# The last second-layer product ahead of the broadcasts of maximum and sum, in an attention and block-convolution kernel

**Trace summary.** The page is one execution under the profiler, slowest core; times in us unless marked ns, Lnnn a source line. Parts: engine busy times, 40 slices in busy tenths (PEclk is TensorE's granted clock), DMA queues, the critical chain, the costliest instruction groups (busy, mean ns, idle before and its releaser), DMA issues.

```text
span 2105.6 us, 31713 instructions
## 1 busy us (share of the span) xinstructions
PE 2048.8 (97%) x8908; PEld 1553.3 (74%) x8908; DVE 1827.8 (87%) x2397; ACT 1774.0 (84%) x2622; POOL 1711.1 (81%) x959
## 2 busy tenths in 40 slices
PE   8999999999999999999999999999999999999997
PEld 7877777777777777777777777777777776777764
DVE  3378889888888888888988898888898999999997
ACT  4477889888889888889888888888888888888886
POOL 3378888988889888889887789888889888888884
PEclk9999999999999999999999999999999999999999
DMA  5212332324553334443456432344454422222212
GB/s 185 81 56 93 130 138 88 120 77 150 197 192 107 111 117 150 158 145 106 145 184 204 159 126 99 102 158 149 163 171 160 152 70 70 70 70 70 70 42 98
DMA packets 130661, 259.51 MB, mean 123 GB/s; under 512 B 15024, under 2 KB 34480, under 8 KB 124208
## 3 DMA queue, kind: packets, MB, share of 16 engines
q1 hardware_dynamic: 130608, 258.80, 37.1%
HBM read 134.22 MB, written 124.52 MB: 123 GB/s over the span
## 4 chain that ended last, share of the span: by engine, by line
PE 71%; DVE 12%; issue 9%; ACT 5%; DMA 2%; POOL 1%; SPq 1%; ACTq 0%; DVEq 0%; POOLq 0%
PE s_ps L479 8%; PE s_ps L480 8%; PE s_ps L481 8%; PE pv_ps L530 7%; PE pv_ps L479 6%; PE pv_ps L480 6%; PE pv_ps L481 6%; DVE sum_sb L1049 4%; PE w_ps L510 4%; PE w_ps L479 3%; PE w_ps L481 3%; PE w_ps L480 3%; DVE max_sb L1026 3%; DVE even_lo L1041 3%; PE s_ps L552 1%
## 5 line engine op out<-in xcount | busy, mean ns | idle before, releaser
L928 POOL TENSOR_TENSOR s_sb<-s_sb,max_all 128x1024 f32<-128x1024 f32 x474 | 1136.0, 2418 | 0.0
L1026 DVE TENSOR_TENSOR max_sb<-s_ps,max_sb 128x1024 f32<-128x1024 f32 x480 | 583.1, 1215 | 36.7 <-ACT s_sb L744 30.2
L744 ACT ACTIVATE s_sb<-s_ps 128x1024 f32<-128x1024 f32 x512 | 526.2, 1028 | 91.0 <-PE s_ps L481 38.3
L1049 DVE TENSOR_TENSOR sum_sb<-p_ps,sum_sb 128x512 f32<-128x512 f32 x736 | 499.2, 678 | 0.0
L479 PE MATMUL s_ps<-q_hi,k_lo 128*128 128x512 f32 x1024 | 487.0, 476 | 10.2 <-DVE max_sb L1023 5.3
L775 ACT ACTIVATE p_ps<-s_sb 128x512 f32<-128x512 f32 x768 | 435.7, 592 | 1.7 <-DVE sum_sb L1049 1.7
L481 PE MATMUL s_ps<-q_hi,k_hi 128*128 128x512 f32 x1024 | 402.7, 393 | 0.0
L480 PE MATMUL s_ps<-q_lo,k_hi 128*128 128x512 f32 x1024 | 402.5, 393 | 0.0
L1041 DVE TENSOR_TENSOR even_lo<-p_ps,even_hi 128x512 fp32r<-128x512 f32 x512 | 348.7, 681 | 59.5 <-ACT p_ps L775 59.4
L914 POOL TENSOR_TENSOR rsum_all<-odd_nat,rsum_all 128x512 f32<-128x512 f32 x224 | 294.9, 1316 | 106.8 <-ACT odd_nat L779 106.8
L479 PEld LDWEIGHTS s_ps<-q_hi,k_lo 128*128 128x128 f32 x1024 | 192.6, 188 | 109.4 <-issue 36.2
(11 more groups left out here) (175 smaller groups left out, 3191.7 us busy)
## 6 DMA issues: line engine op xcount, KB each, us to landing
x_raw<-in_x_dram SPq DMA_DIRECT2D x128, 256.0 KB, 5.4
xs_hi_scratch<-xs_hi SPq DMA_DIRECT2D x24, 1024.0 KB, 4.4
xs_lo_scratch<-xs_lo SPq DMA_DIRECT2D x24, 1024.0 KB, 7.2
xs_hi<-xs_hi_scratch SPq DMA_DIRECT2D x92, 256.0 KB, 4.9
xs_lo<-xs_lo_scratch SPq DMA_DIRECT2D x92, 256.0 KB, 5.8
out_dram<-x_raw SPq DMA_DIRECT2D x62, 256.0 KB, 3.5
q_hi_scratch<-stage_hi SPq DMA_DIRECT2D x31, 256.0 KB, 2.2
q_lo_scratch<-stage_lo SPq DMA_DIRECT2D x31, 256.0 KB, 2.6
```

The source lines that it names most:

```text
L744: act.activation(s_sb[:, p, :, :], s_ps[:, p % 2, :, :], ACT.Copy).then_inc(s_saved, 1)
L928: pool.tensor_tensor(s_sb[:, p, :, :], s_sb[:, p, :, :], max_all[:, None, :].broadcast_to([P, 2, QC]), ALU.subtract)\
L1026: dve.tensor_tensor(max_sb[:, :, :], s_ps[:, p % 2, :, :], max_sb[:, :, :], ALU.max)\
L1049: dve.tensor_tensor(sum_sb[:, :], p_ps[:, i % 2, :], sum_sb[:, :], ALU.add)\
```

**Old kernel.**

| what | value |
|---|---|
| median of 3 runs | 2107.99 us (2106.16 to 2109.5) |
| profiled execution, its own time | 2107.38 us |
| its span | 2105.6 us |
| TensorE matmuls busy | 2048.8 us, 97% |
| VectorE busy | 1827.8 us, 87% |
| ScalarE busy | 1774.0 us, 84% |
| GpSimd busy | 1711.1 us, 81% |
| DMA, mean over the span | 123 GB/s |
| GpSimd's wait for the copy of the maximum | 209.0 us, 32 times |

**Task.**

```python
q = einsum('oc,bcn->bon', wq, xf) + bq[:, None]      # 128 x 4096 per image; k and v alike
energy = einsum('bci,bcj->bij', q, k)
attn = softmax(energy, axis=-1)
out = einsum('bcj,bij->bci', v, attn)
out = einsum('oc,bcn->bon', wo, out) + bo[:, None]
x = out.reshape(b, c, h, w) + x                      # layer 0

xr = transpose(x, (0, 2, 3, 1)).reshape(B, H, W, 4, 128)
out = einsum('bhwij,ijk->bhwik', xr, wc)
return gelu(x + out, approximate=False)              # layer 1
```

**Modification.** On TensorE the third product goes ahead of the maximum's transposes and the fourth ahead of its broadcast, and with that ahead of the sum's broadcast too. On ScalarE all four GELUs go ahead of the copy of the maximum. The conditions `if ahead` go away since this function always runs with it set.

```diff
@@ TensorE, end of period(g) @@
                     layer2(1, raw, y_ps[1])
-                if ahead:
-                    max_transpose(g + 1)
                 if y:
                     pe.wait_ge(xy_loaded[2], 16 * g if raw else xy_count(g - 1))
                     layer2(2, raw, y_ps[2])
-                if ahead:
-                    max_broadcast(g + 1)
-                sum_broadcast(g)
+                max_transpose(g + 1)
                 if y:
                     pe.wait_ge(xy_loaded[3], 16 * g if raw else xy_count(g - 1))
                     pe.wait_ge(y_saved, START + CT * (g - 1) + 1)
                     layer2(3, raw, y_ps[3])
+                max_broadcast(g + 1)
+                sum_broadcast(g)
                 if ahead:
                     values(LAST, g)
@@ ScalarE, end of period(g) @@
                 if y:
-                    for c in range(CT - 1):
+                    for c in range(CT):
                         layer2(c, g - 1, y_buf[c], y_ps[c], not project)
                 max_copy(g + 1)
-                if y:
-                    layer2(CT - 1, g - 1, y_buf[CT - 1], y_ps[CT - 1], not project)
                 act.activation(warm[:, :], ones[:, :], ACT.Exp)
```

**Effect.** The edit cost 0.62% of the run time.

The changed kernel took 2119.99 us (median of 4 runs, 2118.38 to 2123.19), the kernel before beside it 2107.43 us. The ratio is 1.0062, with a 95% interval of 1.0049 to 1.0075: slower by 0.6%. The profiled span went from 2105.6 to 2117.9 us, 12.3 us more.

The account below looks back on a forecast made before the run. TensorE, busy 97% of the span around a boundary, was taken to be bounded by when it may issue, so only waits could move; 31 boundaries times 0.3 us gave +9 us: 2117 us, range 2105 to 2126.

Parts of the forecast that it names:

- The second block of scores waits for the reciprocal: At a period boundary: the reciprocal ends at 1013.54 instead of 1012.29, so this block starts at 1013.6 instead of 1012.89.
- The first product with the values comes 0.33 us later: At a period boundary, after the second block of scores: this product, formerly at 1014.67, starts about 0.33 us later.
- Little is taken back, since TensorE is full behind it: Behind the first product with the values: TensorE is full, so little of the roughly 0.33 us delay is recovered.
- The copy of the maximum comes about 1.1 us later, behind the last GELU: On ScalarE at a boundary: the copy, ended at 1008.90 before, follows the last GELU, about 1.1 us later.
- GpSimd's lag is absorbed in the period: On GpSimd: subtractions come about 1.1 us later with the copy of the maximum, a lag expected to be absorbed.
- The transposes gain at most 0.1 us: On TensorE: the maximum's transposes come one product later, behind the fold of the maximum, gaining at most 0.1 us per boundary.
- All the idle time ahead of the transposes, 17.6 us, goes: Faster case: reciprocal's delay hidden, 17.6 us idle in 28 places goes, 2090 us; faster by over 0.2% given 0.12.
- 31 times 0.3 us: The forecast's sum: 31 boundaries each losing 0.3 us, +9 us in all, giving 2117 us.

**Why the time was forecast right and the reason was not.**

**What was forecast.** 2117 us, from one cause: the fourth product ahead of the broadcasts makes the sum's broadcast and so the 3.36 us reciprocal later, the second block of scores waits for it, each boundary loses about 0.3 us, and little is given back. The kernel took 2119.99 us. Direction and size were right; the chain that was named carries only a small part.

**The main cause, in two parts.** First, with the fourth product ahead of the broadcasts, the copy of the maximum, on which GpSimd's whole run of subtractions hangs, starts 7.10 us behind the first product of the boundary instead of 5.92. From that copy to the next first product the changed kernel needs 56.47 us, and nothing tried on the reciprocal moved this number. The kernel before took 57.52 us there, so it had 1.05 us in hand, which the change used up: the copy is 1.18 us later, 1.05 us recovered, 0.13 us lost per ordinary period (63.44 to 63.58 us). In periods 1 to 8, where a second-layer product is longer, it is 1.55 against 1.19, a loss of 0.36; in the last periods, without projections, 1.03 against 1.25, a gain of 0.22. In sum about 4.4 us. The chain can be followed one step further. From the copy to ScalarE's exponential of pair 9, which waits for GpSimd's subtractions, it is 34.2 us in both kernels; from that exponential to the next first product it is 23.3 us before and 22.3 us in the changed kernel. So GpSimd's run had slack before and has none now.

Second, there are four boundaries where keys and values for the next image are reloaded. In three of them the fourth product now comes before its input has landed (waits of 2.06, 1.47 and 2.05 us, against one of 0.33 us before), and in the other it waits 0.4 us for the first GELU, which frees its bank: 6.5 us in the traces, of which about 1.4 us are a drop of TensorE's clock behind the first of these waits (last section). With the old order at these four boundaries alone the kernel took 2114.9 us instead of 2120.0. Of the 12.3 us of span, 4.4 and 6.5 are these two parts, 1.2 lie in front of the first boundary and vary as much between kernels that are alike there, and 0.3 behind the last.

| kernel | first product to copy | copy to next first product | ordinary period | time, us |
|---|---|---|---|---|
| before | 5.92 | 57.52 | 63.44 | 2107.4 |
| changed | 7.10 | 56.47 | 63.58 | 2120.0 |
| changed, reciprocal replaced by a copy of 0.69 us | 7.11 | 56.48 | 63.58 | 2112.3 |
| changed, sum's broadcast ahead of the fourth product | 7.88 | 56.46 | 64.34 | 2135.6 |
| changed, reciprocal replaced by a copy, GpSimd's last remainder of x made behind the subtraction of pair 9 | 7.11 | 56.29 | 63.40 | 2109.1 |

(Medians over boundaries 9 to 13 and 16 to 21; all in us. Each column is a median of its own. Where the reciprocal is a copy, the division by the sum is left out.)

**Step by step.**

- "The second block of scores waits for the reciprocal": true. From the first block to the second it took 2.63 us instead of 1.78, 0.85 us against the 0.71 forecast.
- "The first product with the values comes 0.33 us later": true behind the first product, 12.64 us instead of 12.29.
- "Little is taken back, since TensorE is full behind it": the step that failed. 0.23 us of it came back by the next boundary (50.93 us instead of 51.16). And the whole wait could be removed without any gain: with the reciprocal replaced by a copy of 0.69 us the product came 0.4 us earlier and the ordinary period was the same to 0.01 us. From the copy of the maximum at boundary 0 to the one at boundary 30 it took 1861.8 us before, 1872.7 us in the changed kernel and 1872.6 us with the short reciprocal. With the sum's broadcast moved ahead of the fourth product nothing waited for the reciprocal, and the kernel took 2135.6 us, 15.6 us more than the changed one. The reciprocal is a real path only at the end, where the last one is waited for: behind the last copy of the maximum a short one takes 3.7 us off the kernel before and 5.2 us off the changed one, and the change itself made this stretch only 0.3 us longer.
- "The copy of the maximum comes about 1.1 us later, behind the last GELU": the size is right, 1.18 us, the reason is not. The copy waits for TensorE's broadcast of the maximum: with the last GELU put back behind it, it still started 7.10 us behind the first product.
- "GpSimd's lag is absorbed in the period": the second failed step, and the one that carries the ordinary boundaries. GpSimd works without a pause from the copy to beyond pair 9, 34 us of subtractions, remainders and sums, so a copy that is 1.2 us later is a pair 9 that is 1.2 us later: ScalarE waited 1.66 us there instead of 0.65. With one remainder of 1.3 us taken out of GpSimd's way, on top of the short reciprocal, the period fell by 0.18 us where projections run and by nothing where none do. That, and the 23.3 us behind pair 9 that came back with it, show that GpSimd's chain binds at pair 9. What sets the 63.40 us once it does not is not shown, nor is what binds in the last periods, beyond that it starts at the copy: from there to the next first product it is 49.40 us in the changed kernel and in all that were made from it, and 50.65 us in the kernel before.
- "The transposes gain at most 0.1 us": mis-sized. From the first product to the last product with the values of the boundary, with the same matmuls in it, it took 7.36 us instead of 7.58 in ordinary periods, 7.37 instead of 7.74 in the last ones.
- "All the idle time ahead of the transposes, 17.6 us, goes" (the strongest way to a faster kernel): the number was read wrongly. It counts the weight loads' idle time with that of the matmuls, and the matmuls alone idled 3.3 us in 4 places before and 3.0 us in 2 places after, so 17.6 us were never there to gain.
- The four boundaries with reloads were not in the sum. The rows used were of one quiet boundary; the wait of 0.33 us for the same load, in the trace before, said that there the fourth product was already at its limit.
- Nothing was forecast for ScalarE's order, and nothing lies there: with the copy of the maximum put back ahead of the last GELU the kernel took 2119.4 us.

So 31 times 0.3 us for the wrong gate, where the right one cost about 4.4 us, and 6.5 us that were not seen, met close to the measured sum by chance. The Trainium skill, Perfetto Trace Analysis, section Optimization Strategies, advises to work on the engines that block the critical path when TensorE idles for them. The changed kernel agrees only in part: the profile names VectorE's reciprocal as what TensorE idles for, 0.69 us in the boundary shown, and removing that idle time gave 0.3 us over the periods 1 to 29 together, since the chain that starts at the copy of the maximum held the next first product where it was.

**What to carry to other kernels.**

In a loop of engines that feed each other, measure between two points of a candidate path (here copy of the maximum to next first product) across variants: a path that binds kept its length to 0.02 us (56.46 to 56.48 us where the period moved from 63.58 to 64.34), while a wait next to it may come and go without moving the period. When an operation is moved earlier, ask not only what it delays but what it now arrives ahead of, and look at the worst boundary, not a quiet one: a load that was waited for once, for 0.33 us, became three stalls of 1.47 to 2.06 us when its reader moved up by 1.65 us (6.18 us behind the first product before, 4.53 after). And work that starts a long unbroken run on another engine, like the copy that GpSimd waits for, is to be kept ahead of work that nobody waits for.

**What was not expected of the hardware.**

At boundary 14 of the changed kernel TensorE stood still for 2.06 us, and soon after ran at half its clock. Busy time by stretch, PEclk is the granted clock (columns: stretch, us, PE, PEld, DVE, ACT, POOL busy, then clock, DMA share, GB/s):

```profile
1076.00:1078.00 2.00, 0.00 (x0) 0.00 (x0) 1.72 (x3) 0.77 (x2) 0.00 (x0) 1.00 0.98 327
1078.00:1080.00 2.00, 1.97 (x8) 1.62 (x9) 0.00 (x0) 0.01 (x1) 0.00 (x0) 0.80 0.89 307
1080.00:1082.00 2.00, 2.00 (x10) 1.90 (x10) 0.00 (x0) 0.98 (x2) 0.00 (x0) 0.50 0.68 180
1082.00:1083.00 1.00, 1.00 (x5) 0.80 (x4) 0.28 (x1) 0.98 (x2) 0.62 (x1) 0.69 1.01 322
```

During the standstill itself the granted clock was still 1.00; it fell while TensorE was at work again, and was back at 1.00 from 1083 on. The granted clock of 0.50 is 1.2 GHz, that of 1.00 is 2.4 GHz. The column broadcast in this stretch took 1.91 us where it takes 1.05 at the full clock, and the boundary 11.13 us up to its last product with the values; in the kernel with the reciprocal replaced by a copy, after a standstill of 1.88 us and at a granted clock of 1.00 all through, it took 9.51 us. Less the 0.18 us by which the standstill was shorter, the dip cost about 1.4 us on top of the wait. At boundary 22 the changed kernel stood still for 2.05 us and the clock stayed at 1.00; why it fell at the one and not at the other is not shown. The Trainium skill, TensorE: Matmul & The Clock Gate, section Part 1: The HAM clock gate (the "warmup" mystery), says that the array runs at 1.2 GHz when idle and that activity brings it to 2.4 GHz; the levels agree with these rows.

Moving one pair of loads (256 KB each) ahead of a spill, with nothing added, lengthened the waits for that spill from 11.9 to 39.4 us over the kernel.
